# Last layer of a four-layer network: the order of group sums, results and turns in its quantised feed-forward stage

### What does this kernel compute?

```python
# end of the fourth mixer, per image
out = m0_sum * v + SCALE * einsum('bnd,bde->bne', q, ktv) - diag[..., None] * v
x = x + einsum('bchw,oc->bohw', out, wo) + bo
# fourth feed-forward stage
def quantize(x):                     # per group of 3 images
    gamma = max(abs(ag))             # one number for the whole group
    return clip(ag * 128 / (gamma + EPS), -128 + EPS, 128 - EPS)
def bitlinear(x, W, b):
    return quantize(einsum('btc,oc->bto', x, binarize(W)) + b)
t = to_tokens(x)
h = bitlinear(layernorm(t), W1, b1)  # 96 -> 384
t = t + bitlinear(gelu(h), W2, b2)   # 384 -> 96
```

### What was edited?

At the end of the mixer, VectorE adds the last term for group 1 too. In the stage, VectorE does for each group what ScalarE's `scale_term`, GpSimd's `add_term` and the batched sums did: one multiply-add for the term (groups 2 to 4), the sums and the moments. GpSimd keeps the power and the shift, group by group. `add_results(i-1)` comes in period i, behind `clip`, instead of `add_results(i-2)` ahead of `factors`. On ScalarE `normalise(i+2)` comes between `ups_out(i+1)` and the gelus, and `tokens_out` after the first gelu. On TensorE `turn(i+2)` moves from ahead of `downs(i, 0)` to between `downs(i, 1)` and `downs(i, 2)`, and both `stay_awake` calls of the stage go.

```diff
@@ -2114,6 +2114,7 @@
                     dve.sem_inc(S["first_var"], 1)
             dve.wait_ge(S["y_out"], NI)
             add_m0(NT - 2, NT)
+            add_m0(TG, 2 * TG)
             dve.wait_ge(S["first_rstd"], 1)
             for n in range(TG):
                 normalise_tile(dve, N, N["xn"][:, 0, n, :], X, n)
@@ -2247,6 +2248,7 @@
 def l3_ffn(nc, T, A, out):
@@ -2279,14 +2281,13 @@
         dn = [s.psum(f"dn{i}", [P, 512]) for i in range(2)]
         up = [s.psum(f"up{i}", [P, 512]) for i in range(UPS)]
         gp = s.psum("gp", [P, 512])
-        names = ("consts", "scaled", "x_done", "var_done", "pow_done", "rstd_done", "dve_step", "xn_done", "turned",
+        names = ("consts", "var_done", "pow_done", "rstd_done", "dve_step", "xn_done", "turned",
         S = {n: s.sem(n) for n in names}
         block = ctx.enter_context(nc.Block())
         LIM = float(np.float32(QB - Q_EPS))
         TB = TOKS - 512
-        BATCHES = ((TG, 2 * TG), (2 * TG, 3 * TG), (3 * TG, QT))
         @block.sync
         def _(sp):
@@ -2300,41 +2301,27 @@
         @block.gpsimd
         def _(pool):
-            def add_term(g):
-                wait(pool, S["scaled"], min(g, 2))
-                x = X[:, TG * g:TG * (g + 1), :]
-                pool.tensor_tensor(x, x, kv[:, TG * g:TG * (g + 1), VW], ALU.add).then_inc(S["x_done"], 1)
-
-            def rstd_of(n):
-                part = slice(*BATCHES[n])
-                wait(pool, S["var_done"], n + 1)
+            for g in range(1, QG):
+                part = slice(TG * g, TG * (g + 1))
+                pool.wait_ge(S["var_done"], g)
                 pool.tensor_tensor(N["rstd"][:, part], N["var"][:, part], N["mhalf"][:, part], ALU.pow
                                    ).then_inc(S["pow_done"], 1)
-                wait(pool, S["pow_done"], n + 1)
+                pool.wait_ge(S["pow_done"], g)
                 pool.tensor_tensor(N["shift"][:, part], N["shift"][:, part], N["rstd"][:, part], ALU.mult
                                    ).then_inc(S["rstd_done"], 1)
-
-            add_term(1)
-            add_term(2)
-            rstd_of(0)
-            add_term(3)
-            add_term(4)
-            rstd_of(1)
-            rstd_of(2)
         @block.vector
         def _(dve):
             chain = Chain(dve, S["dve_step"])
-            def sums(n):
-                lo, hi = BATCHES[n]
-                wait(dve, S["x_done"], hi // TG - 1)
+            def group_sums(g):
+                lo, hi = TG * g, TG * (g + 1)
+                if g > 1:
+                    chain.sync(dve.scalar_tensor_tensor(out=X[:, lo:hi, :], in0=kv[:, lo:hi, VW], scalar=m0[:, 0:1],
+                                                        in1=X[:, lo:hi, :], op0=ALU.mult, op1=ALU.add))
                 for n in range(lo, hi):
                     last = dve.bn_stats(N["stats"][:, n, :], X[:, n, :])
                 chain.sync(last)
-
-            def moments(n):
-                lo, hi = BATCHES[n]
                 variances(dve, chain, N, lo, hi)
                 dve.tensor_scalar(N["shift"][:, lo:hi], N["mean"][:, lo:hi], -1.0, None, ALU.mult
                                   ).then_inc(S["var_done"], 1)
@@ -2391,16 +2378,13 @@
             dve.memset(inv_qb[:, :], 1.0 / QB).then_inc(S["consts"], 1)
             chain.sync(dve.memset(bmax[:, :], 0.0))
-            sums(0)
-            moments(0)
-            up_maxima(0, range(UPS))
-            sums(1)
-            moments(1)
-            up_maxima(0, range(UPS, MS))
+            group_sums(1)
+            up_maxima(0, range(MS))
             up_maximum(0)
             dve.sem_inc(S["max_done"], 1)
             factors(0)
             clip(0)
+            group_sums(2)
             for i in range(QG):
                 if i + 1 < QG:
                     up_maxima(i + 1, range(UPS))
@@ -2410,29 +2394,22 @@
                     up_maxima(i + 1, range(UPS, MS))
                     up_maximum(i + 1)
                 dve.sem_inc(S["max_done"], 1)
-                if i >= 2:
-                    add_results(i - 2)
-                if i == 0:
-                    sums(2)
                 factors(i + 1)
                 if i + 1 < QG:
                     clip(i + 1)
-                if i == 0:
-                    moments(2)
+                if i >= 1:
+                    add_results(i - 1)
+                if i + 3 < QG:
+                    group_sums(i + 3)
             results(QG - 1)
             dve.sem_inc(S["max_done"], 1)
-            add_results(QG - 2)
             factors(QG + 1)
             add_results(QG - 1)
         @block.scalar
         def _(act):
-            def scale_term(lo, hi):
-                term = kv[:, TG * lo:TG * hi, VW]
-                act.activation(term, term, ACT.Identity, scale=m0[:, 0:1]).then_inc(S["scaled"], 1)
-
             def normalise(g):
-                wait(act, S["rstd_done"], min(g, 3))
+                wait(act, S["rstd_done"], g)
                 wait(act, S["turned"], g - 1)
                 for j in range(TG):
                     n = TG * g + j
@@ -2453,28 +2430,22 @@
                     act.activation(hid[:, g % 2, k, lo:lo + n], up[m % UPS][:, 0:n], ACT.Copy
                                    ).then_inc(S["up_out"], 1)
-            def gelus(g):
+            def gelus(g, lo, hi):
                 wait(act, S["gam_new"], g + 1)
-                for k in range(KC):
+                for k in range(lo, hi):
                     wait(act, S["clipped"], KC * g + k + 1)
                     h = hid[:, g % 2, k, :]
                     act.activation(h, h, ACT.Gelu, scale=gam[:, 0:1]).then_inc(S["hid_done"], 1)
-            scale_term(1, 2)
             tokens_out(0)
-            scale_term(2, QG)
-            ups_out(0)
-            normalise(1)
-            tokens_out(1)
-            gelus(0)
-            normalise(2)
-            for i in range(QG - 1):
+            for i in range(-1, QG - 1):
                 ups_out(i + 1)
                 if i + 2 < QG:
+                    normalise(i + 2)
+                gelus(i + 1, 0, 1)
+                if i + 2 < QG:
                     tokens_out(i + 2)
-                gelus(i + 1)
-                if i + 3 < QG:
-                    normalise(i + 3)
+                gelus(i + 1, 1, KC)
         @block.tensor
         def _(pe):
@@ -2517,20 +2488,18 @@
             turn(0)
             pe.wait_ge(S["consts"], 1)
             ups(0)
-            stay_awake(pe, gp, ident, 6)
             top_in(0)
             top_out(0)
             turn(1)
             for i in range(QG):
                 if i + 1 < QG:
                     ups(i + 1)
-                    stay_awake(pe, tp[1], ident, 4)
-                if i + 2 < QG:
-                    turn(i + 2)
                 downs(i, 0)
                 top_in(i + 1)
                 downs(i, 1)
                 top_out(i + 1)
+                if i + 2 < QG:
+                    turn(i + 2)
                 downs(i, 2)
             top_in(QG + 1)
             top_out(QG + 1)
```

### Where does the old version spend its time?

One profiled execution on the slowest core, in us unless ns is written; L12 is line 12 of the kernel. 1 busy time (PEld: TensorE's weight loads), 2 busy tenths in 40 slices (PEclk: granted clock), 3 DMA queues, 4 the chain that ended last, 5 costly groups with the idle time before them and its releaser, 6 DMA issues. The chain is left out here.

```text
span 1304.0 us, 24105 instructions
## 1 busy us (share of the span) xinstructions
PE 1180.7 (91%) x8520; PEld 1029.8 (79%) x8520; DVE 808.3 (62%) x2930; ACT 482.9 (37%) x944; POOL 252.6 (19%) x234
## 2 busy tenths in 40 slices
PE   2979999957999999999999999999999997999776
PEld 1978888946999999888897767768988886888555
DVE  6036676736566664676666576654767667676656
ACT  3514333413455544333331323233333332232552
POOL 3002212122010100312121443332121212211200
PEclk9998999976999999899998999999999999999786
DMA  3201000010000000000000000000000000000000
GB/s 133 84 5 65 18 25 23 1 49 1 2 2 1 2 1 2 1 1 0 0 1 1 2 1 2 2 1 2 2 0 0 0 1 1 1 2 1 4 10 37
DMA packets 11562, 15.69 MB, mean 12 GB/s; under 512 B 7385, under 2 KB 9007, under 8 KB 11346
## 3 DMA queue, kind: packets, MB, share of 16 engines
q1 hardware_dynamic: 10754, 12.86, 3.0%
q10 hardware_dynamic: 720, 1.66, 0.3%
HBM read 11.37 MB, written 3.15 MB: 11 GB/s over the span
## 5 line engine op out<-in xcount | busy, mean ns | idle before, releaser
L943 PEld LDWEIGHTS moe_dn<-all_w,moe_hid 128*128 128x128 f32 x2304 | 269.9, 192 | 5.4
L943 PE MATMUL moe_dn<-all_w,moe_hid 128*128 128x96 f32 x2304 | 271.7, 275 | 0.0
L878 ACT ACTIVATE moe_hid<-moe_up 128x512 f32<-128x512 f32 x288 | 169.9, 599 | 231.6 <-PE moe_up L935 219.2
L933 PE MATMUL moe_up<-front_xh,front_w1h 97*128 97x512 f32 x288 | 122.4, 425 | 0.7 <-PEq L1474 0.4
L935 PE MATMUL moe_up<-front_xl,front_w1h 97*128 97x512 f32 x288 | 114.0, 396 | 0.0
L827 DVE SCALAR_TENSOR_TENSOR all_X<-moe_dn,front_gate,all_X 128x96 f32 (+1 forms) x384 | 95.2, 310 | 29.3 <-PE moe_dn L943 24.6
L934 PE MATMUL moe_up<-front_xh,front_w1l 97*128 97x512 f32 x288 | 113.4, 394 | 0.0
L819 DVE SCALAR_TENSOR_TENSOR all_X<-all_b,front_gate,all_X 128x96 f32 (+1 forms) x384 | 102.6, 329 | 13.9 <-DVE all_X L827 7.6
L1371 PE MATMUL l1c_o<-l1c_vs,l1c_pt 128*128 128x64 f32 x768 | 94.4, 277 | 0.5 <-DVE l1c_ro L1149 0.5
L1371 PEld LDWEIGHTS l1c_o<-l1c_vs,l1c_pt 128*128 128x128 f32 x768 | 91.8, 195 | 2.9 <-issue 0.9
L1115 DVE TENSOR_REDUCE l1c_nmax<-l1c_sc 128x2 f32<-128x512 f32 x96 | 61.8, 685 | 40.8 <-PE l1c_sc L1338 40.1
(11 more groups left out here) (399 smaller groups left out, 2059.0 us busy)
## 6 DMA issues: line engine op xcount, KB each, us to landing
all_w<-w SPq DMA_DIRECT2D x3, 582.0 KB
all_w<-w SPq DMA_DIRECT2D x3, 576.0 KB
all_X<-x_rows SPq DMA_DIRECT2D x2, 768.0 KB, 7.0
conv_scratch<-all_X SPq DMA_DIRECT2D x2, 768.0 KB, 3.2
all_X<-conv_scratch SPq DMA_DIRECT2D x2, 768.0 KB, 4.8
out_tokens<-l3f_y SPq DMA_DIRECT2D x5, 288.0 KB, 2.1
l0c_band<-band ACTq DMA_DIRECT2D x1, 1248.0 KB, 9.4
all_b<-b SPq DMA_DIRECT2D x3, 192.0 KB
```

Of the source, the lines that this page charges most:

```text
L878: act.activation(hid[:, n, :], up[n % UPS][:, :], ACT.Gelu).then_inc(hid_done, 1)
L933: pe.matmul(bank, w1h[:, n, :], xh[:, p, :], start=True, stop=False)
L943: last = pe.matmul(dn[e % 2][:, j * C:(j + 1) * C], hid[:, n, j * P:(j + 1) * P], w2[:, n, :], start=(k == 0), stop=(k == KC - 1))
```

### How fast was the old version?

| | before |
| --- | --- |
| time, median of 3 runs | 1303.06 us (1302.83 to 1305.04) |
| the profiled execution: time / span | 1306.18 us / 1304.0 us |
| PE busy | 1180.7 us, 91% |
| DVE (VectorE) busy | 808.3 us, 62% |
| ACT (ScalarE) busy | 482.9 us, 37% |
| POOL (GpSimd) busy | 252.6 us, 19% |
| mean granted TensorE clock | 0.952 |
| last feed-forward stage | from 1205.5 us to the end at 1304.0 us |

### Did it help?

The edit saved 0.71% of the run time.

The changed kernel took 1296.61 us, median of 20 runs, against 1303.5 us for 20 runs of the kernel before. The ratio is 0.9929 with a 95% interval of 0.9901 to 0.9958: 0.7% less, or 6.9 us between the medians.

A forecast was written before the change was run, and what follows sets the result against it. The change was taken to act in the last 100 us, where no engine is full and the order on VectorE and ScalarE sets the period. -5 -6 +2 +2 -1 = -8 us gives 1295 us, range 1286 to 1303.

The forecast's parts named there:

- The opening, -5 us: Start of the last stage: group 1 then needs only sums, so the scale's matmul comes near 1213, 5 us less.
- The normalisations moved into the wait for the scale, -6 us: Last stage's periods: six normalisations behind the copies lie in the scale's shadow, 2 us in each of three periods.
- VectorE's added work, +2 us: Last stage: three terms, group sums and clip-and-adds on VectorE ahead of the next maxima give back about 2 us.
- The missing fillers, +2 us through the clock: Last stage: without filler matmuls, some more half-clock stretches where TensorE waits for VectorE's sums, 2 us more.
- its strongest case against itself: Last stage without filler: TensorE mostly at 1.2 GHz, each period 4 us longer, 1308 us; chance of slower 0.12.
- The end, -1 us: End of the last stage: one clip-and-add fewer before the last scale gives 1 us less.

The follow-up runs named there:

- the opening alone: Kernel before with VectorE adding group 1's term at the mixer's end, its sums first alone, group 2's sums behind first clip: 1302.8 us against 1302.3, lower groups.

### Why the prediction came out right in its total, and where its steps were wrong

The prediction was 1295 us, 8 us less than before, and 1296.6 us was measured, 6.9 us less. That the total fits so well is in part luck. The times of either kernel fall in two groups about ten microseconds apart, and like for like the kernel got 11 to 12 us faster; more runs after than before lay in the upper group, and that took part of it back. What parts the groups is, in the kernel after, a fall of the clock in code that the change doesn't touch. Below, like runs are those of the lower group, given as a median, and the stage is the last feed-forward stage, from its first turn to VectorE's last operation, in one profiled execution each.

**The main cause of the gain** is the order of work on TensorE and ScalarE in the last stage. In the kernel before, ScalarE did the six normalisations of the next group (2.25 us) between the gelus of one group and the copies of the next, so TensorE waited up to 5.50 us for a PSUM bank; and TensorE had fillers, a turn and a second-layer part queued ahead of the small matmul on which the next scale hangs. With both orders changed, the fillers gone and all else as before, the stage went from 95.9 to 85.1 us and like runs from 1304.8 to 1296.2 us. With TensorE's order alone (fillers gone, turn moved) the like runs took 1302.1 against 1302.3 us: TensorE still waited 4.90 us for a bank, and moving one obstacle only let the stage run into the other. ScalarE's order wasn't tried alone. From the first matmul of one scale to that of the next, the four later groups took 17.0, 18.1, 15.5 and 11.0 us before and 13.0, 12.6, 14.0 and 12.0 us after: the gain lies in the opening and the first two of these, and the last one got slower.

**The opening, -5 us** (the first scale comes that much earlier): right for the scale. Its matmul came 5.2 us earlier (7.3 and not 12.5 us after the stage's first turn), of which 0.35 us are paid ahead of the stage, where VectorE now adds one more term. Part of what went was a collision. In the kernel before, one small addition on VectorE took 1.37 us and its neighbours 0.16 us, while GpSimd's addition ran:

```profile
1209.00 1.44 POOL L2306 TENSOR_TENSOR all_X<-all_X,l_kv 128x576 f32<-128x576 f32 x1 [1.19 <-ACT l_kv L2432]
1209.00 0.17 DVE L1919 TENSOR_TENSOR l_diff<-l_stats 128x6 f32<-128x6 f32 x1
1209.09 1.37 DVE L1920 TENSOR_TENSOR l_mean<-l_stats 128x6 f32<-128x6 f32 x1
1210.38 0.16 DVE L1921 TENSOR_TENSOR l_var<-l_stats 128x6 f32<-128x6 f32 x1
```

The Trainium skill, "SBUF — State Buffer", SBUF: two separate sides, states that VectorE and GpSimd share a pair of ports that one instruction holds to its end, and that a VectorE operation with two inputs in SBUF is stopped by a GpSimd one that reads SBUF. These rows agree: 1.2 us lost, and once more at 1214.38 us. Alone, the opening gave 3.5 us of stage and nothing in like runs; on top of the two orders it gave 6.2 us of stage and 5.1 us of time. A term of the opening is worth what the periods behind it let through.

**The normalisations moved into the wait for the scale, -6 us**: the mechanism was right, and so was the sum: 6.8 us of stage, measured as ScalarE's order on top of TensorE's. Like runs gained 5.9 us, or 8.4 us when each is read against the kernel before on its own chip (8.6 less and 0.2 less). The prediction put 2 us in each of three periods; they gave 2.0, 4.5 and 2.0 us, and the fourth cost 1.7. The prediction also didn't say that TensorE's turn has to move with them, since the turn waits for these normalisations; that follows from the order of the code, and no run shows it.

**VectorE's added work, +2 us**: right for the stage, 2.5 us. With everything of the change but this part, the stage was 78.9 us against 81.4 us, and 2.0 us of that lie at one place, where VectorE's term and sums (2.9 us together) stand ahead of the maxima. Like runs show less: 13.7 us under their own kernel before (three runs) against 12.1 us for the kernel after.

**The missing fillers, +2 us through the clock**: wrong, in sign. This is the step that failed. The prediction expected more half-clock stretches without them, and in its strongest case against itself a stage mostly at 1.2 GHz. With the fillers put back into the kernel after, the mean granted clock of the stage stayed at 0.86, and the stage took 84.9 and not 81.4 us. The fillers stood ahead of the scale's matmul: the wait between the last maximum and that matmul grew by 3.2 us over the five groups. The prediction counted only what they do to the clock and not what they cost in TensorE's queue. That queue was a whole term left out: between the kernels before and after, the same wait fell by 9.5 us over the four later groups, though most of it counts only once the normalisations are out of the way. The worry about the clock has a place where it holds in part: with the fillers away and the turn moved, but the normalisations left where they were, the mean granted clock of the stage was 0.74 and not 0.79. How much of that is the fillers and how much the turn wasn't separated.

**The end, -1 us**: from the last group's first-layer matmuls to the last operation it takes 29.0 us, before 29.4 us: 0.4 us less. The missing clip-and-add at the last scale shows (4.1 and not 4.9 us from its first matmul to the end), but the same work now stands ahead of VectorE's additions for the last group but one, and TensorE waits longer for them, first before, then after:

```profile
1285.25 2.87 PE L2510 MATMUL l3f_dn<-all_l_w,l3f_hid 128*128 128x96 f32 x12 [1.99 <-DVEq L2360]
```

```profile
1282.53 2.87 PE L2481 MATMUL l3f_dn<-all_l_w,l3f_hid 128*128 128x96 f32 x12 [3.33 <-DVEq L2347]
```

The three second-layer parts there still run at 1.2 GHz in both kernels.

**What took part of the gain back**: the end of the third mixer, far ahead of the change, in code both kernels share. In some runs of the kernel after the granted clock falls to half there; in the profiled execution, from the upper group, it was 0.57 on average from 876 to 904 us. In a lower-group execution with the same code up to the last stage it was 0.94, and that stage began 9.7 us earlier. Sixteen matmuls that do nothing, put at that place, left all ten runs in one group and the clock at full. So for the kernel after this stretch is shown to part the groups, 10 of 20 runs in the upper one. For the kernel before (6 of 20) it is not shown: only an execution of its lower group was profiled, with the clock at 1.00 there, and in a later set its upper group reached over 9.5 us, so more than this one stretch may be behind it. The different shares are not an effect of the change as far as the runs show: in two further sets the kernel before had 16 of 31 and 7 of 12 runs in its upper group. The Trainium skill, "TensorE: Matmul & The Clock Gate", What's actually happening, says that the unit that sets the clock watches the array's activity on a timer that doesn't start with the kernel, so that the place of a change of clock varies from run to run. That runs of one kernel differ at this place fits that, but here the clock fell in some runs and hardly or not at all in others, which is more than a shifted place, and no run here shows the timer itself.

Open is why the stage got 14.5 us shorter and like runs only 12.1 us. The stage's own length repeats within 0.1 us between two profiled executions of the same stage code, so chance inside the stage is unlikely. Of the difference, 0.35 us are the added term ahead of the stage; the rest lies ahead of the stage too, or in the choice of the profiled executions: where the third mixer kept its clock, the stage began anywhere from 1203.5 to 1208.0 us in six executions of different variants. A few microseconds of a like-run difference between two variants can come from there, which is why the opening alone has a range and not a number.

### What carries over to other kernels?

When several engines in order serve one short chain, look in each engine's own queue for what stands ahead of the instruction that the chain waits for. Here it was fillers, a turn and six normalisations, none of which the chain needed at that moment, and taking them away on one engine gave almost nothing until it was done on the second too. A filler matmul that is meant to keep the clock up is paid in the queue: here 22 of them cost 3.4 us of stage and brought no clock where an urgent matmul came next, while 16 at another place cost 4 to 5 us and saved a fall that costs about ten in half of the runs. Before a gain of under one per cent is read off two medians, the single times should be looked at: where they form groups, compare group with group, and look for the stretch where the granted clock differs.

### What did the runs show of the hardware that was not expected?

- A stretch where TensorE has little idle time can still fall to half clock in part of the runs. In the kernel after TensorE was busy without a gap from 850 to 876 us, then stood idle for 0.15 and 0.57 us, and at about 879 us the granted clock fell and stayed at half until about 903 us (0.51 on average, TensorE busy 21.8 of 24 us). In a lower-group execution of a variant with the same code there the clock was 0.94 from 876 to 904 us, and the last stage began 9.7 us earlier.
- At the end of the stage the granted clock stayed at half though TensorE was busy 9.51 of the 10 us from 1285 to 1295 us in the kernel before. What it had done before the fall was to stand idle for 2.0 us at 1283.3.
- Removing fillers doesn't by itself say which way the clock goes. With 22 fillers gone and the turn moved but the normalisations in their old place the stage's mean granted clock was 0.74, before 0.79; in the kernel after it was 0.86 with and without the fillers. What came with the rise was less waiting: both orders gave 0.80, and the opening on top 0.85.
